# GNN and expert FFN kernel: the row norm, transposes and first batch-norm statistics as one pipeline over chunks, and edge tiles counted by products with ones

### What does this kernel compute?

```python
# N = 6250 nodes, D = 256, E = 106250 edges sorted by dst
def _gin_conv(x, src, dst, n, W1, b1, gamma, beta, W2, b2):
    agg = jax.ops.segment_sum(x[src], dst, num_segments=n)
    h = x + agg
    h = jax.nn.relu(_batchnorm(h @ W1 + b1, gamma, beta))
    return jax.nn.relu(h @ W2 + b2)
...
    h = _batchnorm(_layernorm(x), g0, b0)     # <- the front of the kernel
    h = relu(_gin_conv(h, src, dst, ..., layer 1))
    h = relu(_gin_conv(h, src, dst, ..., layer 2))
    x = x + h
    x = x + shared_ffn(_layernorm(x)) + routed_ffn(_layernorm(x))   # 8 experts, top 2
```

### What does the change do?

The pieces of X become five. The scales of the row norm are made in eight groups of chunks of their own, and VectorE, ScalarE and TensorE walk one schedule of steps over the chunks. The batch statistics of a chunk stand two steps behind its normalisation. The last edges of the 832 tiles lie 8 to a partition on 104 partitions; GpSimd writes all 1280 bounds along the row, VectorE compares them with the 8 columns, and TensorE sums the comparisons over partitions by 80 products with a column pair of ones.

```diff
-PIECE = (0, 4, 8, 16, CHUNKS)
+PIECE = (0, 1, 4, 10, 17, CHUNKS)
+NORMED = (0, 1, 3, 6, 10, 15, 19, 22, CHUNKS)
+NORM_GROUPS = len(NORMED) - 1
+EDGES_AT = 9
+LAST_ROWS = EDGE_TILES // 8
+def norm_group(c):
+    return sum(c >= start for start in NORMED[1:])
+def group_ended(c):
+    return norm_group(c) if 0 <= c < CHUNKS and c + 1 in NORMED else None
+def norm_step(c):
+    g = norm_group(c)
+    return NORMED[g + 1] + 1 + c - NORMED[g]
...
 # GpSimd, behind the constants and ahead of the gathers
+            nc.gpsimd.iota(BOUNDROWI[:, 0:DENSE_BATCHES, :], [[BT * NODE, DENSE_BATCHES], [WIN, 128]], ...)
+            nc.gpsimd.iota(BOUNDROWI[:, DENSE_BATCHES:SIDES, 0:whole * SLOTS]..., ...)
+            nc.gpsimd.iota(BOUNDROWI[:, DENSE_BATCHES:SIDES, whole * SLOTS:128], ...)
+            pool.wait_ge(pool_const, 16)
+            nc.gpsimd.tensor_copy(BOUNDROW, BOUNDROWI).then_inc(pool_const, 1)
...
 # ScalarE
-            act.dma_start(LASTI, dst[127:128, :].partition_broadcast(128)).then_inc(edges_in, 16)
+            act.dma_start(LASTI[0:LAST_ROWS, :], dst[127:128, :].rearrange("o (p j) -> (o p) j", j=8)).then_inc(edges_in, 16)
...
-            for i in range(PIECES):
-                ln_sqrt(i)
-                act.wait_ge(ln_ready, i + 1)
-                normalise(PIECE[i], 0, staged)
-                chunks(act, normalise0, PIECE[i], PIECE[i + 1] - 1)
-                keep_turned0(PIECE[i + 1] - 1, (PIECE[i + 1] - 1) % 2)
+            for s in range(norm_step(CHUNKS - 1) + 1):
+                if group_ended(s - 1) is not None:
+                    ln_sqrt(group_ended(s - 1))
+                for c in range(CHUNKS):
+                    if norm_step(c) == s:
+                        act.wait_ge(ln_ready, norm_group(c) + 1)
+                        normalise(c, c % 2, staged)
+                        if c > 0:
+                            keep_turned0(c - 1, (c - 1) % 2)
+            keep_turned0(CHUNKS - 1, (CHUNKS - 1) % 2)
...
 # TensorE
-            chunks(pe, lambda c, p: turn(c, p, feat0))
+            for j in range(8):
+                pe.wait_ge(below_ready, j + 1)
+            for c in range(SIDES):
+                for j in range(8):
+                    t = nc.tensor.matmul(below_psum[:, c, :], BELOW[0:LAST_ROWS, j, c, :], ONES16[0:LAST_ROWS, :],
+                                         start=j == 0, stop=j == 7)
+            t.then_inc(ones_summed, 1)
+            for c in range(CHUNKS):
+                turn(c, c % 2, feat0)
...
 # VectorE
+            def compare_bounds():
+                dve.wait_ge(edges_in, 16)
+                link(v.tensor_copy(LAST[0:LAST_ROWS, :], LASTI[0:LAST_ROWS, :]))
+                dve.wait_ge(pool_const, 17)
+                for j in range(8):
+                    v.tensor_scalar(BELOW[0:LAST_ROWS, j, :, :], BOUNDROW[0:LAST_ROWS, :, :], LAST[0:LAST_ROWS, j:j + 1],
+                                    None, ALU.is_gt).then_inc(below_ready, 1)
             def tiles_below():
-                dve.wait_ge(edges_in, 16)
-                link(v.tensor_copy(LAST, LASTI))
-                link(*[v.tensor_scalar(BELOW[:, c, :], LAST, BOUND[:, c:c + 1], None, ALU.is_lt)
-                       for c in range(SIDES)])
-                link(v.tensor_reduce(COUNT, BELOW[:, :, :], AX.X, ALU.add))
+                dve.wait_ge(ones_summed, 1)
+                link(v.tensor_copy(COUNT, below_psum[:, :, 0]))
                 v.tensor_scalar(TILEI, COUNT, 128.0, None, ALU.mult).then_inc(bounds_ready, 1)
...
-            layer_norm_piece(0)
-            scale_piece(0)
-            for i in range(PIECES - 1):
-                layer_norm_piece(i + 1)
-                if i == 0:
-                    tiles_below()
-                chunks(dve, count0, PIECE[i], PIECE[i + 1])
-                if i == 1:
-                    first_edges()
-                scale_piece(i + 1)
-            chunks(dve, count0, PIECE[PIECES - 1], CHUNKS)
+            compare_bounds()
+            for s in range(norm_step(CHUNKS - 1) + 3):
+                if s < CHUNKS:
+                    row_stats0(s)
+                if group_ended(s) is not None:
+                    dve.wait_ge(ln_stats, 2 * s + 2)
+                    row_moments(moments_in, normed_tiles(group_ended(s)))
+                if s == 1:
+                    tiles_below()
+                if s == EDGES_AT:
+                    first_edges()
+                for c in range(CHUNKS):
+                    if norm_step(c) + 2 == s:
+                        count0(c, c % 2)
+                if group_ended(s - 1) is not None:
+                    layer_norm_scale(ln_std, ln_ready, group_ended(s - 1) + 1, normed_tiles(group_ended(s - 1)))
```

More of the change, by code:

```diff
@@ L277, in build @@
         IOTAI = early(512).bitcast(I32)
-        LASTI, LAST = early(EDGE_TILES).bitcast(I32), early(EDGE_TILES)
+        LASTI, LAST = early(8).bitcast(I32), early(8)
         at[0] = -(-at[0] // 8) * 8
         BELOW_AT = at[0]
-        BELOW = nc.alloc_sbuf_tensor_at("below", [128, SIDES, EDGE_TILES], F16, offset=H_AT + 4 * at[0])
-        early(SIDES, EDGE_TILES // 2)
+        BELOW = nc.alloc_sbuf_tensor_at("below", [128, 8, SIDES, 128], F16, offset=H_AT + 4 * at[0])
+        early(8, SIDES * 128 // 2)
         HIGH = early(SIDES, 128)
         DROW, SROW = HIGH.bitcast(I32), early(SIDES, 128).bitcast(I32)
+        BOUNDROWI, BOUNDROW = DROW, SROW.bitcast(F32)
         HIGH = HIGH[:, 0:DENSE_BATCHES, :]
@@ L287, in build @@
         SF, RELF, INSIDE = [cut(HX, BELOW_AT + i * SIDES * 128, [SIDES, 128]) for i in range(3)]
-        assert 3 * 128 <= EDGE_TILES // 2
+        assert 3 * SIDES <= 8 * SIDES // 2
         BOUND, EXTRA, FIRST, COUNT = early(SIDES), early(SIDES), early(SIDES), early(SIDES)
@@ L332, in build @@
         ONES = sb("ONES", [128, 128])
+        ONES16 = sb("ONES16", [128, 2], F16)
         TRI = sb("TRI", [NODE, NODE])
@@ L367, in build @@
         pool_const, const_ready, dve_chain = map(sem, ("pool_const", "const_ready", "dve_chain"))
+        below_ready, ones_summed = map(sem, ("below_ready", "ones_summed"))
         ln_stats, moments_in, ln_std, ln_ready = map(sem, ("ln_stats", "moments_in", "ln_std", "ln_ready"))
@@ L372, in build @@
         h0_staged, h0_made, h0_ready = map(sem, ("h0_staged", "h0_made", "h0_ready"))
-        edge_rows_in, bounds_ready, key_chain, keys_ready, inside_summed, inside_counted, good_ready = map(
-            sem, ("edge_rows_in", "bounds_ready", "key_chain", "keys_ready", "inside_summed", "inside_counted",
+        edge_rows_in, bounds_ready, key_chain, keys_ready, inside_summed, good_ready = map(
+            sem, ("edge_rows_in", "bounds_ready", "key_chain", "keys_ready", "inside_summed",
                   "good_ready"))
@@ L395, in build @@
             sem, ("relu_ready", "y_ready", "y_taken", "h0_high", "h1_high", "h1_ready", "x2_ready", "x2_stats"))
-        moments_mid, ln2_std, ln2_ready = map(sem, ("moments_mid", "ln2_std", "ln2_ready"))
         half2, logit_done, logit_kept = map(sem, ("half2", "logit_done", "logit_kept"))
@@ L474, in build @@
         z_psum = [PS[:, 3, side * CH:(side + 1) * CH].rearrange("q (k n) -> q k n", k=KD) for side in range(2)]
+        below_psum = PS[:, 7, 0:2 * SIDES].rearrange("p (c o) -> p c o", o=2)
         key_psum = [PS[:, b, 0:512] for b in (4, 5, 6, 7, 0)]
@@ L654, in edge_rows @@
                     in_offset=bass.IndirectOffsetOnAxis(ap=starts[:, c:c + 1], axis=0)).then_inc(edge_rows_in, 16)
+            nc.gpsimd.iota(BOUNDROWI[:, 0:DENSE_BATCHES, :], [[BT * NODE, DENSE_BATCHES], [WIN, 128]], base=0,
+                           channel_multiplier=0).then_inc(pool_const, 1)
+            whole = 128 // SLOTS
+            nc.gpsimd.iota(BOUNDROWI[:, DENSE_BATCHES:SIDES, 0:whole * SLOTS].rearrange("p b (t s) -> p b t s", s=SLOTS),
+                           [[BT * NODE, SLOT_BATCHES], [NODE, whole], [0, SLOTS]], base=DENSE * NODE,
+                           channel_multiplier=0).then_inc(pool_const, 1)
+            nc.gpsimd.iota(BOUNDROWI[:, DENSE_BATCHES:SIDES, whole * SLOTS:128],
+                           [[BT * NODE, SLOT_BATCHES], [0, 128 - whole * SLOTS]], base=(DENSE + whole) * NODE,
+                           channel_multiplier=0).then_inc(pool_const, 1)
+            pool.wait_ge(pool_const, 16)
+            nc.gpsimd.tensor_copy(BOUNDROW, BOUNDROWI).then_inc(pool_const, 1)
             pool.wait_ge(bounds_ready, 1)
@@ L808, in _, with normed_tiles, ln_sqrt @@
             act.dma_start(B1[:, :, :], b1).then_inc(ffn_small_in, 16)
-            def ln_sqrt(i):
-                act.wait_ge(moments_in, i + 1)
-                t = piece_tiles(i)
+            def normed_tiles(g):
+                return slice(2 * NORMED[g], 2 * NORMED[g + 1])
+            def ln_sqrt(g):
+                act.wait_ge(moments_in, g + 1)
+                t = normed_tiles(g)
                 nc.scalar.activation(LN[:, 0, t], MV[:, t, 1], ACT.Sqrt, bias=EPST[0:NODE]).then_inc(ln_std, 1)
```

(36 more changed lines are left out.)

### What did one profiled run look like?

The page is one execution under the profiler, slowest core; times in us unless marked ns, Lnnn a source line. Parts: engine busy times, 40 slices in busy tenths (PEclk is TensorE's granted clock), DMA queues, the critical chain, the costliest instruction groups (busy, mean ns, idle before and its releaser), DMA issues.

```text
span 2369.2 us, 40207 instructions
## 1 busy us (share of the span) xinstructions
PE 2197.8 (93%) x13600; PEld 1880.8 (79%) x13601; DVE 1257.1 (53%) x3027; ACT 1227.8 (52%) x2172; POOL 1150.7 (49%) x1033
## 2 busy tenths in 40 slices
PE   1689999999999999999997978899999999999997
PEld 1466666666668777777776878889999999999997
DVE  7686766777644333333334865554445554555443
ACT  2776666666634544444443744445544554544443
POOL 2627777777750277777771347661022332333222
PEclk9999999999999999999999989999999999999998
DMA  6368888888876688888887423320033333333222
GB/s 137 96 204 268 270 261 257 260 269 258 261 235 234 208 267 275 278 277 278 274 268 214 115 69 93 91 74 22 22 94 81 80 76 74 51 79 78 45 45 36
DMA packets 188525, 389.29 MB, mean 164 GB/s; under 512 B 30893, under 2 KB 114655, under 8 KB 187528
## 3 DMA queue, kind: packets, MB, share of 16 engines
q0 software_dynamic: 86560, 219.08, 34.1%
q1 hardware_dynamic: 75478, 137.24, 18.6%
q10 hardware_dynamic: 26386, 31.68, 4.2%
HBM read 276.40 MB, written 111.41 MB: 164 GB/s over the span
## 4 chain that ended last, share of the span: by engine, by line
PE 64%; POOL 5%; DVE 5%; DMA 4%; issue 4%; ACT 1%; DVEq 0%; ACTq 0%; SPq 0%; POOLq 0%
PE PS L1181 18%; PE PS L1367 13%; PE PS L1353 11%; PE PS L1197 5%; PE PS L1313 5%; POOL gathered_parts L717 4%; PE PS L1298 3%; DMA gathered_parts<-table,gnn 3%; PE PS L1117 2%; PE PS L1235 2%; PE PS L1244 2%; POOL slots L767 1%; DMA slots<-TMP,POS 1%; PE PS L1253 1%; PE PS L1336 1%
## 5 line engine op out<-in xcount | busy, mean ns | idle before, releaser
L717 POOL DMA_INDIRECT gathered_parts<-table,gnn x720 | 731.1, 1015 | 419.7 <-issue 176.7
L1181 PE MATMUL PS<-parts,counts 125*125 125x512 f32 x3000 | 909.8, 407 | 4.4 <-ACT counts L920 4.4
L1181 PEld LDWEIGHTS PS<-parts,counts 125*125 125x125 f32 x3000 | 544.5, 187 | 115.9 <-DVE parts L1545 2.8
L1619 DVE TENSOR_SCALAR slot_hot<-gnn 128x125 fp32r<-128x125 f32 x720 | 218.0, 305 | 386.7 <-PE PS L1197 385.5
L794 POOL DMA_INDIRECT out<-H,TOKEN x104 | 185.8, 1786 | 452.7 <-DVE TOKEN L1878 419.8
L1041 ACT ACTIVATE FT<-PS,B 128x256 f32<-128x256 f32 x416 | 174.5, 473 | 301.4 <-PE PS L1353 293.2
L885 ACT CAST staged_counts<-PS 128x500 uint8<-128x500 f32 (+1 forms) x390 | 241.0, 626 | 171.9 <-PE PS L1117 167.3
L1367 PE MATMUL PS<-weight,slot_gelu_parts 128*128 128x256 f32 x2496 | 313.3, 285 | 7.4 <-DVE slot_gelu_parts L1860 7.4
L1367 PEld LDWEIGHTS PS<-weight,slot_gelu_parts 128*128 128x128 f32 x2496 | 303.6, 191 | 9.3 <-DVE slot_gelu_parts L1860 9.3
L1353 PE MATMUL PS<-slot_feat_parts,weight 128*128 128x256 f32 x2496 | 308.2, 283 | 0.6 <-issue 0.6
L1353 PEld LDWEIGHTS PS<-slot_feat_parts,weight 128*128 128x128 f32 x2496 | 302.9, 190 | 1.1 <-issue 1.1
(11 more groups left out here) (231 smaller groups left out, 2443.4 us busy)
## 6 DMA issues: line engine op xcount, KB each, us to landing
kept_counts<-staged_counts SPq DMA_DIRECT2D x30, 781.2 KB, 5.4
table<-parts SPq DMA_DIRECT2D x50, 448.0 KB
slots<-gnn ACTq DMA_DIRECT2D x54, 265.0 KB, 5.2
H<-slots SPq DMA_DIRECT2D x51, 265.0 KB, 2.8
z<-gnn SPq DMA_DIRECT2D x100, 125.0 KB, 3.8
restaged_counts<-kept_counts SPq DMA_DIRECT2D x15, 781.2 KB, 6.5
staged_counts<-kept_counts SPq DMA_DIRECT2D x15, 781.2 KB, 6.6
gathered_parts<-table,gnn POOLq DMA_INDIRECT x720, 4.5
```

Source lines behind the costliest of these rows:

```text
L717: nc.gpsimd.indirect_dma_start(out=GATHERED[:, q % RING, s % PER, :].bitcast(F32), out_offset=None, in_=tables[layer], in_offset=bass.Indi ...
L1181: t = nc.tensor.matmul(sum_psum[0][i % 2], A32[0:NODE, h, :], H2[0:NODE, h, :], start=h == 0, stop=False)
L1619: v.tensor_scalar(HOT[:, n % HOTS, 0:NODE], IOTAN, DREL[:, s:s + 1], None, ALU.is_equal)\
```

### How long did it take before?

| | |
|---|---|
| time, median of 3 | 2370.2 us (2367.87 to 2373.58) |
| time of the profiled execution | 2371.31 us |
| its span | 2369.2 us |
| mean granted clock of TensorE | 0.981 |
| PE busy in the span | 2197.8 us (93%) |
| DVE busy | 1257.1 us (53%) |
| ACT busy | 1227.8 us (52%) |
| POOL busy | 1150.7 us (49%) |

### Faster or slower?

New time over old: 0.9970, so close to no change.

The changed kernel takes 2363.6 us (median of 20, 2356.3 to 2368.1) against 2369.5 us for the kernel before (median of 20, 2366.6 to 2373.6). The ratio is 0.9970, with a 95% interval of 0.9962 to 0.9977: faster by 7.1 us, or 5.4 to 9.0 us. The ratio is worked out from all the executions and not from the two medians, which lie 5.9 us apart; both lie inside that interval.

The account below looks back on a forecast made before the run. The prediction took an in-order chain on VectorE to bound the front. Last statistics at 75 us put the first product's input at 78 against 89.84; those 12 us reach the end whole, giving 2358 us, from 2351 to 2365.

Parts of the forecast that it names:

- That the counting comes out of VectorE's chain: Tile counting on VectorE: the 8.82 us reduction goes; eight compares, about 0.86 us each, run from about 7 us.
- That the counts would be there at about 21 us: After the compares, eighty small products put the tile counts at about 21 us, where they stood at 38.23.
- That the first gathers need 14.2 us: The first ten edge gathers land 14.2 us after their start, so first-edge work ends near 41 us, before at 57.
- That there would be no new wait: Second gathers land near 68 us; GpSimd's keys are ready near 93, about 12 us before the tenth chunk asks.
- That 34 us would lie between the first-edge work and the last statistics: From near 41 to 75 us: VectorE has 32 us of work, ScalarE 28 us, and the two interlock.
- That an earlier start reaches the end whole: The time gained in the front, 12 us, should reach the kernel's end whole, as TensorE is busy from about 200 us.
- The premise that TensorE is busy throughout from 200 us on: From about 200 us on TensorE was taken to be busy throughout.
- Small groups as the way to the other side: Eight scale groups cost 1.5 us apiece extra, VectorE waits at 20 us for late products; about 2371 us, no own chance.
- The forecast of 12 us gained: At the end of the front: the first product's input at 78 us against 89.84, 12 us gained.

### Why was the prediction right in direction and too large in size?

**The main cause.** The kernel got faster because the counting of edge tiles left VectorE's chain. With only the counting changed, and the pieces and the order of work left as they were, the kernel is 13.5 us faster (10.4 to 16.6), and the first input of the first product comes at 77.2 instead of 89.8 us. With only the pipeline changed it is 5.2 us faster (2.6 to 7.8), with that input at 86.5 us. Together they give 7.1 us (5.4 to 9.0), with that input at 80.7 us. The two parts do not add up: on top of the new counting the pipeline costs 3.5 us of the front (and 6.4 us of the whole, 13.5 less 7.1), because it brings VectorE to the first-edge work before the gathered edges are there.

**That the counting comes out of VectorE's chain: right.** Ten compares (5.71 us) and a reduction (8.82 us) are gone, and eight compares took 6.46 us where 6.9 were estimated. They run from 7.9 to 14.35 us, mostly in time in which VectorE had nothing else to do, as forecast. With the pipeline alone, and so without them, VectorE stood idle for 4.97 us until the first of X was there at 12.89 us; with them it began on X at 14.27 us, 1.4 us later.

The reduction of 8320 fp16 columns in 8.82 us is 1.06 ns per column. The Trainium skill, in "VectorE: DVE Perf Modes", section "The perf-mode tier table (the rule you actually need)", says that `tensor_reduce` has only the plain mode (1x), for bf16 and for fp32. At one column per cycle of the 0.96 GHz that the Trainium skill gives there (section "Specifications") that makes an estimate of 8.7 us, and the trace agrees (8.82 us).

**That the counts would be there at about 21 us: too late by 4.** The compares were to end at 14 us, which leaves 7 us for the 80 products and for reading their sums. It took 2.7 us: the products 2.27 us, and VectorE had the counts at 17.0 us. The gathers started at 17.5 us.

**That the first gathers need 14.2 us: wrong.** They took 19.95 us from first start to use. The 14.2 us came from a stretch of the kernel before in which X had landed; 21 us earlier X was still on its way. With the last piece of X held back until the gathers had landed, they took 14.7 us and the front ended 5.2 us earlier. This error of 5.7 us and the one of 4 us on the counts nearly cancelled, and the sum had about 1 us to spare (21, 14.2 and 4 us, with 0.5 us until the gathers start, are 40 and not 41): the first-edge work ended at 41.6 us, where 41 was forecast. That it came out so close was luck. The Trainium skill, in "DMA: Bandwidth & Descriptors", section "Queues, rings and completion order", says that each DMA engine takes packets in turn from the queues that have work for it. The trace agrees in kind: the gathers landed a median of 8.3 us after their issue beside X, and 2.5 us without it.

**That there would be no new wait: wrong, and this is the step that cost the most.** The prediction looked for a new wait at the keys, on GpSimd, and found none; there is none (the second gathers are in use at 68.25 us and GpSimd ends its work on the keys at 93.2 us, where 68 and 93 were forecast). It let the first-edge work end when the gathers allowed, and did not ask when VectorE would come to it, nor what stood behind it. The pipeline brought it to step 9 at 30.3 us, and it stood for 7.1 us. Behind that wait, in the same in-order program, stood the scales of the fourth group, so ScalarE did nothing for 13.2 us. With the first-edge work moved from step 9 to step 13, the gathers' data came at the same time (37.35 against 37.44 us), ScalarE waited 2.1 us, the first product's input came at 73.7 instead of 80.7 us, and the whole was 18.3 us faster than before instead of 7.1.

**That 34 us would lie between the first-edge work and the last statistics: too small by 2.5.** It was 36.4 us, from 41.6 to 78.0. VectorE was busy for 30.45 of the 36.5 us from 41.5 to 78.0 us, and waited 4.9 us in six places for a chunk that ScalarE had not yet copied. With the last piece of X held back it was again 36.5 us (36.3 to 72.8), and with the pipeline alone 36.3 us (47.55 to 83.87). The work was priced about right (32 us forecast, 30.45 busy), the interlock too low.

The waits of VectorE in the changed kernel, from 14 to 78 us, show both the stall and the interlock (engine and line, what it waited for, us in total, times, longest):

```profile
DVE H L1485 <- DMA H<-in_dstf,H: 7.1, 1, 7.1
DVE BNSTAT L1549 <- ACT FT L864: 6.1, 8, 1.0
```

**That an earlier start reaches the end whole: held, as closely as these runs tell.** The front ended 9.15 us earlier, the end is 5.4 to 9.0 us earlier. The other four kernels (the counting alone, the pipeline alone, the first-edge work at step 13, the last piece of X held back) had fronts shorter by 12.6, 3.3, 16.1 and 14.3 us, and were faster by 13.5, 5.2, 18.3 and 12.6 us. The differences have both signs, and each of the four fronts lies inside the interval of its end. The changed kernel's own 9.15 us lies just above its interval.

Its profiled execution shows where it lost some of its lead, late in the kernel. It was 12.5 us ahead when the last product of the shared expert began (1708.0 against 1720.5 us), and 8.4 us ahead at the last product of all (2345.5 against 2353.9 us). In between TensorE waited 10.5 us for `slot_gelu_parts` from VectorE, 4.4 us at the longest, where the kernel before waited 7.4 and 1.9 us. In the first two stretches of 10 us behind that last shared product TensorE was busy for 6.43 and 9.15 us at a granted clock of 0.99 and 0.67; in the kernel before it was 8.09 and 10.00 us at 0.93 and 0.90. That is one execution of each, and no run shows that the change is the cause.

The premise that TensorE is busy throughout from 200 us on was too strong: in the kernel before it was busy for 81 of the 100 us from 1270 us, and for 302 of the 340 us after them.

**Small groups as the way to the other side:** they did no harm as such, and the products that were feared to run late ended at 16.77 us, just before VectorE read their sums at 16.81 us. Nor did VectorE stand longer for ScalarE: 6.1 us in eight waits for transposed chunks over the front, where the kernel before stood 9.9 us in twelve. With the stall moved away, the pipeline took the front from 77.2 us (counting alone) to 73.7 us.

The forecast of 12 us gained was made of a front that ended at 78 us; it ended at 80.7 us. The median of 2363.6 us lies within the range of 2351 to 2365 us, near its edge, and the chance of 0.88 for faster went to the right side. That the gain would come out of VectorE's chain in the front was as forecast; that the front missed by only 2.7 us owes much to the two errors that nearly cancelled.

### What carries over to other kernels?

When a change lets an in-order engine run ahead, look for the next thing in its program that waits for a transfer, and put that step behind enough ready work; here four steps later was worth 7 us of the front. A transfer's time is that of the stretch in which it will run: price it from rows in which the same traffic is beside it. When two parts are changed at once, time each alone, since here one part alone was worth about twice the whole.

### What did the runs show of the hardware?

The 80 products of 104x128 by 104x2 in fp16, each with a weight load of its own, took 2.27 us in all, 28 ns apiece.

What X does to the gathers goes by how much of it is on its way. The ten gathers took 14.2 us from first start to use where the queue that carries X had 0.4% of the 16 DMA engines' time (the kernel before), 14.1 and 14.7 us at 55.8% and 56.9% (the pipeline alone, and the last piece of X held back), 17.1 us at 87.2% (the counting alone) and 19.95 us at 97.8% (the changed kernel). In these five kernels the delay came only when that queue had nearly all of the engines.

The time from the first input of `first_product` to the first product of layer 0 differs between kernels whose work there is the same: 65.7 us in the kernel before (89.84 to 155.52), 65.2 us with the last piece of X held back (75.50 to 140.7), 63.5 us in the changed kernel, 63.5 us with the pipeline alone (86.54 to 150.06), 62.9 us with the first-edge work at step 13 (73.74 to 136.6) and 62.4 us with the counting alone (77.22 to 139.62). All six show a granted clock below 1.00 around the first product of layer 0. The two longest show it in one more stretch, well ahead of that, and the four shorter ones do not. These are windows of TensorE, with its busy time, the granted clock and the DMA share, first of the kernel before, then with the last piece of X held back, then of the changed kernel:

```profile
100.00:110.00 10.00, 9.99 (x38) 0.83 0.70 215
110.00:120.00 10.00, 8.88 (x43) 1.00 0.91 274
```

```profile
110.00:120.00 10.00, 7.70 (x34) 0.83 0.41 124
120.00:130.00 10.00, 9.98 (x51) 1.00 0.73 222
```

```profile
100.00:110.00 10.00, 9.07 (x44) 1.00 0.84 263
110.00:120.00 10.00, 6.86 (x39) 1.00 0.66 200
```

A mean of 0.83 over 10 us is 1.2 GHz for a third of it, and 2.4 GHz else. In the kernel before TensorE had been busy for 5.16 of the 10 us ahead of it, with the last piece of X held back for 8.06. What decides whether a kernel meets such a stretch was not tested. It may be part of why single executions of the same kernel lie up to 12 us apart (2356.3 to 2368.1 us). The profiled pair alone, 8.95 us apart, would have told the gain 2 us too large.
